# The short gate block is made first in each feed-forward chunk

### What does this kernel compute?

```
x = x + attention(layernorm(x))            # 16 heads, causal
h = layernorm(x)
gate, up = h @ lut[gate_idx].T, h @ lut[up_idx].T     # 256 -> 688
y = (silu(gate) * up) @ lut[down_idx].T               # 688 -> 256
x = x + y
```

### What was edited?

The blocks are made in the order 5, 0, 1, 2, 3, 4 (`ORDER`), and the banks alternate by place in that order. The down products start their accumulation with block 5, go on with 0 to 3, and the second pass of each half is over block 4, a full one with three terms. The statistics of the next chunk's rows are taken two tiles before place 2, one before place 3, one before place 4 (before: one, one, two). The tail makes the short block and block 0. One wait of VectorE on its own work is added after the clearing of the short block's rows.

```diff
--- before.py
+++ after.py
@@ -84,7 +84,8 @@
     CH = 512
     NCHUNK = B * S // CH
 
-    STATS_AT = {OC - 4: (0,), OC - 3: (1,), OC - 2: (2, 3)}
+    ORDER = [OC - 1, *range(OC - 1)]
+    STATS_AT = {OC - 4: (0, 1), OC - 3: (2,), OC - 2: (3,)}
     TC = CH // P
 
 
@@ -709,13 +710,14 @@
             act.wait_ge(scale_ready, 1)
             act.wait_ge(lut_scaled, 1)
 
-            def silu_part(oc):
-
+            def silu_part(i):
+
+                oc = ORDER[i]
                 act.wait_ge(f_gu_ready, n(f_gu_ready))
                 if oc < OC - 1:
-                    nc.scalar.activation(silu[:, oc % 2, :], GB[oc % 2], ACT.Silu, scale=gate_scale[:, 0:1]).then_inc(f_silu_ready, 1)
+                    nc.scalar.activation(silu[:, i % 2, :], GB[i % 2], ACT.Silu, scale=gate_scale[:, 0:1]).then_inc(f_silu_ready, 1)
                 else:
-                    nc.scalar.activation(silu[HALF_P:HALF_P + LAST, oc % 2, :], GB[oc % 2][0:LAST, :], ACT.Silu,
+                    nc.scalar.activation(silu[HALF_P:HALF_P + LAST, i % 2, :], GB[i % 2][0:LAST, :], ACT.Silu,
                                          scale=gate_scale[0:LAST, 0:1]).then_inc(f_silu_ready, 1)
 
             def x_high(c, p, bank):
@@ -770,8 +772,8 @@
                     out_chunk(NG * NU - 1)
                 if not nxt:
                     banks.turns = TAIL_TURNS
-                    for oc in range(2):
-                        silu_part(oc)
+                    for i in range(2):
+                        silu_part(i)
                     for job in TAIL:
                         job_part(job)
 
@@ -781,8 +783,8 @@
 
 
             for c in range(NCHUNK):
-                for oc in range(0 if c else 2, OC):
-                    silu_part(oc)
+                for i in range(0 if c else 2, OC):
+                    silu_part(i)
                 for p in range(TC // 2) if c + 1 < NCHUNK else []:
                     act.wait_ge(f_tr_ready, n(f_tr_ready))
                     x_high((c + 1) % 2, p, TB[p])
@@ -1015,19 +1017,20 @@
                                                xh16[:, c, :, cols].rearrange("p k (t r) -> p t k r", t=2),
                                                ALU.subtract)
 
-            def hidden(oc):
-
+            def hidden(i):
+
+                oc = ORDER[i]
                 dve.wait_ge(f_silu_ready, n(f_silu_ready))
                 if oc < OC - 1:
-                    rows, up, low = slice(0, P), UB[oc % 2], hlo[:, oc, :]
+                    rows, up, low = slice(0, P), UB[i % 2], hlo[:, oc, :]
                 else:
-                    rows, up, low = slice(HALF_P, HALF_P + LAST), GB[oc % 2], hhi[0:LAST, oc, :]
-                for to in (hf[rows, oc % 2, :], hhi[rows, oc, :]):
+                    rows, up, low = slice(HALF_P, HALF_P + LAST), GB[i % 2], hhi[0:LAST, oc, :]
+                for to in (hf[rows, i % 2, :], hhi[rows, oc, :]):
                     last = nc.vector.scalar_tensor_tensor(out=to, in0=up[rows, :], scalar=gate_scale[rows, 0:1],
-                                                          in1=silu[rows, oc % 2, :], op0=ALU.mult, op1=ALU.mult)
+                                                          in1=silu[rows, i % 2, :], op0=ALU.mult, op1=ALU.mult)
                 last.then_inc(f_gu_free, 1)
                 own()
-                nc.vector.tensor_tensor(low, hf[rows, oc % 2, :], hhi[rows, oc, :].bitcast(F32),
+                nc.vector.tensor_tensor(low, hf[rows, i % 2, :], hhi[rows, oc, :].bitcast(F32),
                                         ALU.subtract).then_inc(f_h_ready, 1)
 
             def body(b, carry, nxt):
@@ -1131,6 +1134,7 @@
                         job_part(job)
                         if i == 0:
                             nc.vector.memset(hhi[:, OC - 1, :].bitcast(F32), 0.0)
+                            own()
                         if i < 2:
                             hidden(i)
 
@@ -1145,12 +1149,12 @@
                 dve.sem_inc(f_stored[i], 16)
             for c in range(NCHUNK):
                 ahead = c + 1 < NCHUNK
-                for oc in range(0 if c else 2, OC):
-                    if ahead and oc in STATS_AT:
-                        chunk_stats((c + 1) % 2, STATS_AT[oc])
-                    if ahead and oc == OC - 1:
+                for i in range(0 if c else 2, OC):
+                    if ahead and i in STATS_AT:
+                        chunk_stats((c + 1) % 2, STATS_AT[i])
+                    if ahead and i == OC - 1:
                         rows_var(TC, ROW_LIFT)
-                    hidden(oc)
+                    hidden(i)
                 if ahead:
                     norm_rows((c + 1) % 2)
                 for t in range(TC):
@@ -1329,10 +1333,11 @@
             def gate_weight(at, high):
                 return (wh16 if high else wl16)[:, at:at + P]
 
-            def gates(c, oc):
-
+            def gates(c, place):
+
+                oc = ORDER[place]
                 pe.wait_ge(f_gu_free, n(f_gu_free))
-                for at, dst in ((gate_at, GB[oc % 2]), (up_at, UB[oc % 2]))[0:2 if oc < OC - 1 else 1]:
+                for at, dst in ((gate_at, GB[place % 2]), (up_at, UB[place % 2]))[0:2 if oc < OC - 1 else 1]:
                     terms = [(k, wh, xh) for k in range(KD) for wh, xh in ((1, 1), (0, 1), (1, 0))]
                     for i, (k, wh, xh) in enumerate(terms):
                         last = nc.tensor.matmul(dst, gate_weight(at(k, oc), wh), (xh16 if xh else xl16)[:, c, k, :],
@@ -1464,13 +1469,13 @@
 
             for c in range(NCHUNK):
                 ahead = c + 1 < NCHUNK
-                for oc in range(0 if c else 2, OC):
-                    gates(c % 2, oc)
+                for place in range(0 if c else 2, OC):
+                    gates(c % 2, place)
                 for p in range(TC // 2):
                     if ahead and p == 1:
                         for i in range(TC // 2):
                             transpose_pair(i, TB[i], f_tr_ready)
-                    for pieces in (range(OC - 1), range(OC - 1, OC)):
+                    for pieces in (ORDER[:-1], ORDER[-1:]):
                         for i in range(2):
                             t = 2 * p + i
                             if 0 in pieces:
@@ -1481,9 +1486,9 @@
                                 terms = ((1, 1), (0, 1), (1, 0)) if oc < OC - 1 else ((1, 1), (1, 0))
                                 for j, (hh, wh) in enumerate(terms):
                                     last = nc.tensor.matmul(YB[i][:, 0:D], (hhi if hh else hlo)[:, oc, t * P:(t + 1) * P],
-                                                            weight(DOWN0 + oc * D, D, wh), start=oc == 0 and j == 0,
-                                                            stop=oc == OC - 1 and j == len(terms) - 1)
-                            if OC - 1 in pieces:
+                                                            weight(DOWN0 + oc * D, D, wh), start=oc == ORDER[0] and j == 0,
+                                                            stop=oc == ORDER[-1] and j == len(terms) - 1)
+                            if ORDER[-1] in pieces:
                                 last.then_inc(f_y_ready, 1)
                 if ahead:
                     pe.wait_ge(f_xT_ready, n(f_xT_ready, 2))
```

### What does the profiler show before the change?

One profiled execution on the slowest core, in us unless ns is written; L12 is line 12 of the kernel. 1 busy time (PEld: TensorE's weight loads), 2 busy tenths in 40 slices (PEclk: granted clock), 3 DMA queues, 4 the chain that ended last, 5 costly groups with the idle time before them and its releaser, 6 DMA issues.

```text
span 863.9 us, 19894 instructions
## 1 busy us (share of the span) xinstructions
PE 736.8 (85%) x7366; PEld 421.6 (49%) x7366; DVE 732.0 (85%) x2198; ACT 526.1 (61%) x1054; POOL 244.0 (28%) x246
## 2 busy tenths in 40 slices
PE   3755888888989888898988889988798999999998
PEld 2522444434655443465544345543354666556665
DVE  7778989999988999998899999889943778777775
ACT  2621687887668788866888877788894122121211
POOL 5510354545435454533545443000000000000000
PEclk9955899999999999999999999999999999999999
DMA  6253001023230102323010232300011101111100
GB/s 208 57 140 98 2 3 50 27 62 87 76 99 2 50 27 63 88 71 103 3 50 26 63 87 66 108 3 3 3 50 50 49 18 44 37 50 49 50 25 24
DMA packets 52667, 46.94 MB, mean 54 GB/s; under 512 B 6774, under 2 KB 46297, under 8 KB 52572
## 3 DMA queue, kind: packets, MB, share of 16 engines
q1 hardware_dynamic: 50572, 43.37, 17.8%
q10 hardware_dynamic: 2000, 2.31, 0.9%
HBM read 28.61 MB, written 16.78 MB: 53 GB/s over the span
## 4 chain that ended last, share of the span: by engine, by line
DVE 43%; PE 34%; ACT 12%; DMA 4%; issue 3%; SPq 1%; ACTq 1%; DVEq 0%; POOL 0%; POOLq 0%
DVE maxj L877 12%; DVE mfull L881 10%; ACT probs L762 8%; PE sc L1338 7%; PE ov L1424 5%; PE mx L1203 4%; PE mx L1483 4%; DVE picked L1121 4%; PE sc L1255 3%; PE mx L1228 3%; DMA xin<-in_L_attn_x_dram 2%; PE mx L1338 2%; DVE xnT L1026 2%; DVE hhi L1026 2%; PE sc L1250 1%
## 5 line engine op out<-in xcount | busy, mean ns | idle before, releaser
L762 ACT ACTIVATE probs<-sc,escale 128x512 f32<-128x512 f32 (+1 forms) x640 | 378.9, 649 | 69.1 <-PE sc L1255 58.7
L626 POOL TENSOR_TENSOR wlook<-wlook,picked 128x484 f32<-128x484 f32 x144 | 177.9, 1242 | 246.4 <-DVE picked L1121 245.9
L877 DVE CUSTOM_DVE_ANT_0 maxj<-mx,causal 128x128 bf16<-128x128 f32 (+3 forms) x512 | 219.2, 485 | 9.9 <-PE mx L1228 8.1
L881 DVE TENSOR_REDUCE mfull<-mx 128x1 f32<-128x512 f32 x256 | 162.3, 682 | 19.8 <-PE mx L1228 19.4
L1424 PE MATMUL ov<-probs,vaug 128*32 128x256 f32 (+1 forms) x2560 | 163.1, 369 | 0.0
L1228 PE MATMUL mx<-ks,qs 48*128 48x512 f16 (+3 forms) x768 | 117.2, 342 | 47.4 <-DVE mdiag L877 18.7
L1255 PE MATMUL sc<-qs,ks 50*128 50x256 f16 (+1 forms) x1280 | 118.7, 264 | 29.2 <-ACT probs L762 28.5
L1424 PEld LDWEIGHTS ov<-probs,vaug 128*32 128x32 f32 x2560 | 65.8, 110 | 67.6 <-issue 41.1
L571 POOL TENSOR_TENSOR rstd<-var,minus_half 128x4 f32<-128x4 f32 (+1 forms) x12 | 15.4, 1284 | 292.3 <-DVE var L817 292.3
L716 ACT ACTIVATE probs<-sc,gate_scale 128x512 f32<-128x512 f32 x40 | 27.5, 687 | 111.9 <-PE sc L1338 81.3
L1255 PEld LDWEIGHTS sc<-qs,ks 50*128 50x128 f16 x1280 | 47.4, 95 | 86.8 <-ACT probs L762 69.4
(11 more groups left out here) (156 smaller groups left out, 1221.5 us busy)
## 6 DMA issues: line engine op xcount, KB each, us to landing
parts_scratch<-parts SPq DMA_DIRECT2D x16, 512.0 KB, 3.2
qs<-parts_scratch SPq DMA_DIRECT2D x90, 64.0 KB, 2.3
ks<-parts_scratch SPq DMA_DIRECT2D x90, 64.0 KB, 2.2
xres<-in_L_attn_x_dram SPq DMA_DIRECT2D x32, 128.0 KB, 2.2
x_scratch<-x2t SPq DMA_DIRECT2D x32, 128.0 KB, 1.7
xin<-x_scratch SPq DMA_DIRECT2D x8, 512.0 KB, 4.1
out_dram<-x2t SPq DMA_DIRECT2D x32, 128.0 KB, 1.8
xin<-in_L_attn_x_dram SPq DMA_DIRECT2D x3, 1024.0 KB, 7.0
```

What stands on the lines that cost most here:

```text
L626: nc.gpsimd.tensor_tensor(w, w, picked[:, step % 2, 0:LW], ALU.add).then_inc(picked_free, 1)
L762: nc.scalar.activation(probs[:, u % NPROBS, par * HP:(par + 1) * HP, 0:w], sc_bank(u, par)[:, :, 0:w], ACT.Exp, scale=escale[:, 0:1]).then ...
L877: last = nc.vector.tensor_tensor_reduce(out=maxj[:, k, col:col + w], in0=src, in1=causal[:, BANK - w:], scale=1.0, scalar=LEAST, op0=ALU.a ...
L881: last = nc.vector.reduce_max(mfull[:, at], src, AX_X)
```

### How fast was the old version?

| what | value |
|---|---|
| time, median of 3 runs | 862.86 us (861.91 to 865.53) |
| profiled execution's own time | 865.67 us |
| its span | 863.9 us |
| granted clock from 680 us to the end | 1.00 of full |
| PE busy over the span | 736.8 us (85%) |
| DVE busy over the span | 732.0 us (85%) |
| L1338 gate and up matmuls, 6 of them | 1.29 to 1.31 us |
| L716 silu of a full block, mean | 687 ns |
| L1026 DVE product of a full block, mean of each of two | 739 to 749 ns |
| L1030 DVE low part, mean | 692 ns |
| load of x for a later chunk, median to landing | 4.1 us |

### Did it help?

Faster: a run takes 1.6% less time than it did.

The changed kernel took 851.69 us, median of 4 runs (850.39 to 853.18), against 863.8 us for the kernel before in the same comparison (861.91 to 865.53). The ratio of the runs is 0.9843, 95% interval 0.9822 to 0.9864: faster by 1.4 to 1.8%. It is not the quotient of the two medians, which is 0.9860 and lies inside the interval. The profiled execution has a span of 850.7 us, 13.2 us less than 863.9.

A forecast was written before the change was run, and what follows sets the result against it. TensorE was taken to bound each feed-forward chunk but for three waits near its end, with VectorE behind them. Six middle chunks 9 us, first 1.3, last nothing: 862.9 - 10.3 = 852.6 us, range 850.3 to 856.5.

The forecast's parts named there:

- The direction and the mechanism in the middle chunks: Feed-forward chunk end: full blocks last, 2.6 us apart instead of 1.3, so VectorE no longer queues; faster by over 0.5% 0.91.
- the size of the gain in a middle chunk: Next half of down products starts at about 730.4 instead of 731.95: 1.5 us in each of six chunks, 9 us.
- 1.55 us: Three TensorE waits near the chunk's end, by the weight loads: 0.59 + 0.65 + 0.31, about 1.55 us.
- The last chunk has no such waits and gives nothing: Last feed-forward chunk: none of the three waits near the end of the other chunks, so no gain.
- The first chunk: Held by a load of x behind the last store; 1.3 us less gate work in the tail gives 1.3 us.
- The danger that was named: First two statistics tiles wait for their x load, hold up VectorE and gate banks, 2 us a chunk: 868 us; slower 0.02.
- without a price: Statistics at two, one and one tiles, 0.34 us each, leave VectorE just level with TensorE's 2.59 us per block.

### Why the forecast had the way and the cause right, and the size too small

The kernel became faster by the order in which the blocks reach VectorE's queue and leave it. Before, a full block (block 4) and the short one came out of TensorE 1.3 us apart at the end of the chunk's gates, while VectorE needed 2.2 us for either (724.98 to 727.17 and 727.80 to 730.00 in one chunk) and 0.63 us for the variance between them. TensorE had begun the down products and waited for one and then the other. With the short block first in gates and down products, the last two blocks come out 2.6 us apart, VectorE is through 3.38 us after the first down product instead of 4.96, and TensorE wants block 4 28 matmuls after the gates instead of 12. The chunk fell from 25.19 to 23.38 us. With the new order in the gates alone and the old order of down products it was 25.20 us, and the kernel showed no change (ratio 1.0008, 0.9991 to 1.0024). With the new order and the old statistics the kernel took 852.14 us, ratio 0.9843, as the whole change; with the statistics alone the ratio was 0.9985, and its interval (0.9965 to 1.0006) holds 1. With the variance taken twice before the last block, 0.64 us more for VectorE, the chunk grew by 0.63 us to 24.01, so VectorE's work at this place is now just level with TensorE's. The new order of down products alone was not run.

Point by point:

- **The direction and the mechanism in the middle chunks were right.** The forecast put VectorE's last block 1.6 us earlier in the chunk and had it end just when the down products reach it. Counted from the gates' first matmul (710.94 before, 707.66 after) it starts 15.30 us in, and the forecast, 726.2 on the old time scale, says 15.3.
- **Where it missed: the size of the gain in a middle chunk.** The forecast had the next half start "at about 730.4 instead of 731.95", and made it 1.5 us in each of six chunks, 9 us. Measured are 1.81 us and 10.9 us. The second half starts 726.86 - 707.66 = 19.20 us into the chunk, 730.14 on the old scale. The forecast took the time from the normed rows' start behind the last block to that half, 1.95 us, from the old kernel, where the short block stands last; in the new one it is 726.86 - 725.03 = 1.83. It also gave the last block 2.2 us, and it took 2.07 (722.96 to 725.03). Its own 1.55 us was rounded down to 1.5 as well, 0.3 us over six chunks.
- **The reading of the waits that seemed to confirm 1.55 us was incomplete.** It added the idle times of the weight loads, 0.59 + 0.65 + 0.31 us, beside a TensorE that was idle for 25.19 - 24.29 = 0.90 us by its busy time. By the distances of the matmuls' starts the same places cost more, as the lines below show. Matmuls in a stream start 0.12 us apart. From 726.51 to 727.17 are 0.66 us, so 0.54 too many, and the next starts 0.22 later, so 0.10 more. From 729.30 to 730.02 it is 0.60 too many, and 0.11 more behind it. The two groups of transposes take 0.51 + 0.83 us until the down products start again, after the change 0.44 + 0.44, so 0.46 more. That is 0.64 + 0.71 + 0.46 = 1.81 us, the whole gain.
- **"The last chunk has no such waits and gives nothing" was wrong.** It gave 0.9 us. It had a wait of the same kind for block 4's low part: the matmuls before and behind it start at 852.45 and 852.99, and the next at 853.21, which is 0.42 + 0.10 us too many. It started its second half 5.39 us after its first, against 4.70 us after the change, 0.7 us of the 0.9. The other 0.2 lie behind that and can't be told from chance: the time from there to the end differed by 0.6 us between kernels that run the same code there (7.38 us in the changed kernel, 8.02 with the variance twice). The chain of waits leads through VectorE's block 4 there (850.77 to 852.94) without showing any idle time.
- **The first chunk gave 1.6 us where 1.3 was forecast, and in part for another reason.** The forecast had this chunk held by a load of x behind the last store of the attention stage. It is the store itself: VectorE waits for it before its first statistics (3.79 us until 669.14 before, 3.66 us until 667.85 after), and the x of these rows had been loaded from 539.5 on. The store is issued 9.34 us after the tail's first gates instead of 10.62 (664.57, 665.74), as 1.3 us less gate work lies in front of it; that part was right. But the earlier store alone gives nothing: with the new order in the gates alone it came as early, 9.33 us, and the stretch took 26.65 us against 26.46 before and 24.87 with the whole change. The gate work left out of the tail comes back in this chunk, and only with the new order of the down products is there a gain.
- **The danger that was named did not come in the middle chunks.** The first two statistics tiles, taken earlier, never waited for their load of x there: they start right behind the block before them, at 714.55, and 23.38 us later in each following chunk. What they cost is in the first chunk, where VectorE has them to do behind its wait for the store: with one tile there instead of two the stretch was 0.35 us shorter (24.52 against 24.87 us).
- **The statistics are a small part, as the forecast took them to be without a price.** They are worth 0.14 us a chunk in the new order and 0.13 in the old one.

The forecast sum was 1.3 + 9 + 0 = 10.3 us; the span shows 1.6 + 10.9 + 0.9, less the 0.1 us by which the stage began later, 13.2 us. The measured 851.69 us is close to the 852.6 forecast in part by luck, as the kernel before took 863.8 us beside it and not the 862.86 that the forecast started from; the medians are 12.1 us apart. The ratio of 0.9843 on 862.86 us gives 849.3, and a saving of 13.6 us: just outside the range of 850.3 to 856.5.

TensorE's timeline of the kernel before, at the three waits:

```profile
726.39 0.28 PE L1483 MATMUL mx<-whi,hlo 128*128 128x256 f32 x1
...
726.51 0.28 PE L1483 MATMUL mx<-wlo,hhi 128*128 128x256 f32 x1
727.17 0.19 PEld L1483 LDWEIGHTS mx<-whi,hhi 128*128 128x128 f32 x1 [0.59 <-DVE hlo L1030]
727.17 0.39 PE L1483 MATMUL mx<-whi,hhi 128*128 128x256 f32 x1 [0.38 <-DVE hlo L1030]
...
727.39 0.28 PE L1483 MATMUL mx<-whi,hlo 128*128 128x256 f32 x1
...
729.30 0.28 PE L1483 MATMUL mx<-wlo,hhi 128*128 128x256 f32 x1
730.02 0.39 PE L1483 MATMUL mx<-whi,hhi 128*128 128x256 f32 x1 [0.45 <-DVE hhi L1030]
730.25 0.28 PE L1483 MATMUL mx<-wlo,hhi 128*128 128x256 f32 x1
...
730.61 0.63 PE L1319 MATMUL ov<-ident,xnT 128*128 128x128 f32 x4
731.12 0.76 PE L1319 MATMUL mx<-ident,xnT 128*128 128x128 f32 x4
731.95 0.39 PE L1483 MATMUL mx<-whi,hhi 128*128 128x256 f32 x1
```

VectorE in the same stretch:

```profile
724.98 0.73 DVE L1026 SCALAR_TENSOR_TENSOR xnT<-sc,gate_scale,probs 128x512 f32<-128x512 f32 x1
...
727.17 0.38 DVE L815 BATCH_NORM_AGGREGATE mv<-stats 128x2 f32<-128x6 f32 x4
...
727.80 0.76 DVE L1026 SCALAR_TENSOR_TENSOR xnT<-sc,gate_scale,probs 48x512 f32<-48x512 f32 x1
...
729.28 0.69 DVE L1030 TENSOR_TENSOR hhi<-xnT,hhi 48x512 fp32r<-48x512 f32 x1
730.00 1.38 DVE L821 TENSOR_SCALAR xnT<-xin,mv,rstd 128x256 f32<-128x256 f32 x4
731.42 0.89 DVE L1162 SCALAR_TENSOR_TENSOR x2t<-mx,down_scale,xin 128x256 f32<-128x256 f32 x2
```

At the first wait the matmul's own line shows 0.38 us of idle time and the weight load's 0.59, while the stream of starts lost 0.64. A wait costs the stretch without starts, 0.54 us here, and 0.10 us between the first matmul behind it and the next. With the statistics put back to one, one and two tiles TensorE waited only 0.04 us in a chunk, no line showed idle time, and the loss was 0.14. The Trainium skill, TensorE: Matmul & The Clock Gate, section Step-by-step: what each phase is for, says that a lone matmul can't hide its drain, while in a stream the drain of one overlaps the fill of the next. This trace agrees as far as it goes: behind the wait the next matmul starts after 0.22 us, in the stream after 0.12. Busy time hides the loss as well: the kernel before was "busy" for 24.29 us in a chunk, the one after for 23.38, with the same matmuls. The Trainium skill, Perfetto Trace Analysis, section Identifying the Most-Contended Engine, calls matmul busy time a poor measure of how close a kernel is to the chip's peak; these two numbers bear it out.

### What carries over to other kernels?

When one engine makes blocks for a second and takes their results back, make the block that is cheap for the first engine, but not for the second, first, and consume the last-made one last. What counts is how far apart the last blocks come and how much other work the consumer has before its first use of each. A new order of making needs the matching order of use: with the new order in the gates alone nothing was gained. Price a wait on TensorE by the distances between the starts of matmuls against those in an undisturbed stream, not by idle or busy time, and check the first and the last round by themselves. An engine that is idle for a fifth of the time may still have next to no room at one place, as doing a 0.64 us step there twice showed by 0.63 us a chunk.

### What did the runs show of the hardware?

The short block costs VectorE no less than a full one. The product of 48 rows takes 0.76 and 0.75 us and its low part 0.69; that of 128 rows 0.74, 0.74 and 0.69, each over 512 columns. What follows also comes a little later: the four normed rows start 0.72 us after the low part's start behind the short block (729.28 to 730.00), and 0.61 behind a full one (724.42 to 725.03). From the rows' start to the first output tile it is then 1.42 us against 1.29. This was the same in the runs with the short block last (1.41 with the statistics alone) and with it first (1.29 and 1.30). Behind the short block the next operation starts when the low part has ended (729.97, 730.00), behind a full one before that (725.11, 725.03). The short block lies in other rows of its tiles than what follows; whether that is the reason wasn't tried.
